# An LSTM in overlapping sweeps: the last sweep ends at place 13 in place of 15 and is compared there with the third sweep

## The chip, the cores and the metric

One Trainium2 chip; the kernel runs as the same program on 8 of its NeuronCores, each on 4 of the 32 rows of the batch, without any exchange between them. The metric is the device time of one execution in microseconds (us), that of the slowest core. The engines of a core are TensorE (PE; PEld is its loading of weights), VectorE (DVE), ScalarE (ACT), GpSimd (POOL) and SyncE (SP, which issues the DMAs).

## What is computed

An LSTM over 256 time steps, with width 256, and its input added to its output:

```python
xW = jnp.einsum('ntd,dg->ntg', x, Wx) + b
def step(carry, xw_t):
    prev_h, prev_c = carry
    a = xw_t + prev_h @ Wh
    i, f, o = sigmoid(a[:, :H]), sigmoid(a[:, H:2*H]), sigmoid(a[:, 2*H:3*H])
    g = tanh(a[:, 3*H:])
    next_c = f * prev_c + i * g
    next_h = o * jnp.tanh(next_c)
    return ((next_h, next_c), next_h)
_, hs = jax.lax.scan(step, (h0, 0), swapaxes(xW, 0, 1))
return x + swapaxes(hs, 0, 1)
```

x is (32, 256, 256), Wx and Wh are (256, 1024), all float32.

## The kernel before

**Sweeps.** The 256 time steps of a batch row are cut into 16 segments of 16 places. A core works on all 16 segments of its 4 rows side by side: 64 columns (COLS). One step of the program moves all 64 columns on by one place. A segment doesn't know the state that its predecessor ends with, so the program sweeps over the places several times, each sweep beginning with the states with which the sweep before ended, shifted by one segment (`s.opens`, L791). PLAN (L63) has four sweeps: places 8 to 15 from a zero state, then three times places 0 to 15: 56 steps, t = 0 to 55. The first sweep and places 0 to 11 of the second are coarse (f16 states and weights, coarse projections); the rest is exact: the state enters as an f16 state `h_hat` of an earlier sweep plus the difference `delta` to it. The third sweep is t = 24 to 39, the last one t = 40 to 55.

**The check.** The result of the last sweep is right if the last two sweeps end with the same states. After the last step VectorE compares cells and states of place 15 between the sweeps, against 2^-19 either way (L925 to L941; the cells of the sweep before were copied by GpSimd into `c_before`, L418 to L420), and the largest deltas of the last sweep against 2^-10 (L933). TensorE counts the agreeing partitions column by column with one matmul (L708), VectorE takes the least count (L943), and all engines read this verdict (`leave_if_agreed`, L333 to L338): with 128 they leave, with less they run a general path of 16 further sweeps, 256 exact steps (`GENERAL`, L64; the `REST` list).

**One exact step.** TensorE (`run`, L628 to L646) waits for the two halves of `delta`, makes 16 matmuls on it with the f16 weights (L617 by way of `recur`), which end the three banks of gates, and then prepares the next step (`inject`, L589 to L611): for each bank two matmuls that bring in the projection of the input (L605) and a share of 32 matmuls on `h_hat` (L617). Two sets of banks alternate. ScalarE (L460 to L476) makes the gates for each half: sigmoid of i and f (L465), tanh of g (L467), then sigmoid of o (L470), and, when the cells are there, their tanh (L474); after a step whose state a later sweep needs, it renews `h_hat` (L457). VectorE (`run`, L788 on) forms for each half the product of f and the cell (`forget`, L798) and of i and g (`enter`, L803), their sum as the new cell (`next_c`, L809), the state (L753) and its delta (L764). After places 3, 7, 11 and 14 of the last sweep it searches the largest delta of up to four places (`largest_delta`, L767, L772). At t = 40 `next_c` also waits for GpSimd's copies (L806, L807).

**Output.** In the last sweep (`s.last`) GpSimd adds state and input for each place (L380) into `y_sb`, and SyncE (`store_all`, L344 to L349) stores places as `STORE_ENDS` (L158) says, each store when its last place is there: 4, 4, 4, 2, 1 and 1 places. SyncE then waits for the verdict and for the stores.

Every engine has its order written out; nothing is scheduled at run time, and engines wait for each other by semaphores alone.

Of the kernel before, what the change touches and what calls it, by code (L numbers as in the profile page):

```python
# [27 lines left out]
P = 128  # L28
B, T, D, H = 32, 256, 256, 256
GATES = 4  # L30
ROWS = B // CORES
SEGMENTS = 16
SEG_LEN = T // SEGMENTS
# [24 lines left out]
DELTA_CHUNK = 4  # L58
DELTA_CHUNKS = SEG_LEN // DELTA_CHUNK

PLAN = [(HALF, SEG_LEN), (0, 3 * SEG_LEN // 4), (0, 0), (0, 0)]  # L63
GENERAL = [(0, 0)] * SEGMENTS  # L64

# [4 lines left out]
class Step:  # L70


    def __init__(self, t, sweep, place, kind, opens, last):
        self.t, self.sweep, self.place = t, sweep, place
        self.kind = kind
        self.coarse = kind == COARSE_STEP
        self.opens = opens
        self.last = last
        self.fresh = False
        self.h_count = 0  # L80
        self.hat_count = 0
        self.hat_needed = 0
        self.bank_set = 0


def steps_of(plan, t0, sweep0, general):
    flat = [(n, place) for n, (first, _) in enumerate(plan) for place in range(first, SEG_LEN)]
    steps = []
    for at, (n, place) in enumerate(flat):
        kind = GENERAL_STEP if general else COARSE_STEP if place < plan[n][1] else DELTA_STEP  # L90
# [11 lines left out]
for s in MAIN[ALL_FULL:]:  # L102
    s.bank_set = (s.t - ALL_FULL) % 2
LAST_SWEEP = len(PLAN) - 1
EXACT = [s for s in MAIN + REST if not s.fresh]
for number, s in enumerate(EXACT):
# [50 lines left out]
COARSE_FROM = {1: (range(REGIONS), FEW), HALF // 2: (range(REGIONS), REST_OF_HALF), HALF: (LATER_COARSE, WHOLE)}  # L157
STORE_ENDS = (4, 8, 12, 14, 15, 16)  # L158


def lstm_residual(nc, x, h0, Wx, Wh, bias, eye, out):
    ctx = ExitStack()
    with ctx:
        def sb(name, shape, dt=F32):
            return ctx.enter_context(nc.sbuf_tensor(name, shape, dt))

        def sem(name):
            return ctx.enter_context(nc.semaphore(name))
# [49 lines left out]

        c_before = sb("c_before", [P, BLOCKS, COLS])
        apart = sb("apart", [P, 2, BLOCKS, COLS - ROWS])  # L220
        delta_max = sb("delta_max", [P, DELTA_CHUNKS])
        agrees = sb("agrees", [P, 2 * BLOCKS * (COLS - ROWS) + DELTA_CHUNKS], BF16)
        below = sb("below", [P, 2, BLOCKS, COLS - ROWS])
        ones = sb("ones", [P, BANK], BF16)
# [43 lines left out]
        s_lo = [sem(f"h_lo{m}_ready") for m in range(BLOCKS)]  # L268
        s_before = sem("c_before_ready")
        s_y = sem("y_ready")  # L270
# [6 lines left out]
        block = ctx.enter_context(nc.Block())  # L277
        N_STORES = len(STORE_ENDS)

        def own(tile, m):  # L280

            return tile[:, m, ROWS:ROWS + COLS]

        def agrees_of(part):

            size = BLOCKS * (COLS - ROWS)
            return agrees[:, part * size:(part + 1) * size].rearrange("p (m c) -> p m c", m=BLOCKS)
# [54 lines left out]
        @block.sync  # L342
        def _(sp):
            def store_all(y_before):  # L344
                start = 0
                for end in STORE_ENDS:
                    sp.wait_ge(s_y, y_before + end)
                    sp.dma_start(out[:, start:end], y_sb[:, start:end]).then_inc(s_stored, 16)
                    start = end  # L349

            with general_path(sp, "sp"):
                store_all(SEG_LEN)
# [12 lines left out]

            store_all(0)
            leave_if_agreed(sp, "sp")
            sp.wait_ge(s_stored, 16 * N_STORES)


        @block.gpsimd
        def _(pool):
            def run(steps):

                for s in steps:
                    h_of = h_f32[s.sweep % 2][:, s.place]
                    if s.last:
                        pool.wait_ge(s_h[0], s.h_count)
                        pool.wait_ge(s_h[1], s.h_count)
                        nc.gpsimd.tensor_tensor(y_sb[:, s.place], h_of, x_sb[:, s.place], ALU.add).then_inc(s_y, 1)  # L380
# [33 lines left out]
            nc.gpsimd.tensor_tensor(h0_parts[:, 2], h0_rest[:, :], h0_parts[:, 1], ALU.subtract).then_inc(s_h0, 1)  # L414
            last_opens = next(s.t for s in MAIN if s.sweep == LAST_SWEEP)
            run(MAIN[:last_opens])

            for m in range(BLOCKS):  # L418
                pool.wait_ge(s_c[m], last_opens)
                nc.gpsimd.tensor_copy(c_before[:, m], own(c, m)).then_inc(s_before, 1)  # L420
            run(MAIN[last_opens:])
            leave_if_agreed(pool, "pool")
# [4 lines left out]
        def _(act):  # L427
# [32 lines left out]
            def run(steps):  # L460
                for s in steps:
# [10 lines left out]
                    for m in range(BLOCKS):  # L472
                        act.wait_ge(s_c[m], t + 1)
                        nc.scalar.activation(tanh_c[:, m], own(c, m), ACT.Tanh).then_inc(s_tanh_c[m], 1)  # L474
                    if t > 1 and t <= len(MAIN) and MAIN[t - 1].hat_count:
# [239 lines left out]
        def _(dve):  # L715
# [50 lines left out]

            def largest_delta(s):  # L767

                chunk = s.place // DELTA_CHUNK
                for m in range(BLOCKS):  # L770
                    dve.wait_ge(s_hi[m], s.t + 1)
                nc.vector.tensor_reduce(delta_max[:, chunk:chunk + 1],  # L772
                                        delta[:, chunk * DELTA_CHUNK:s.place + 1].rearrange("p l m c -> p (l m c)"),
                                        AX_X, ALU.max, apply_absolute_value=True).then_inc(s_delta_max, 1)
# [13 lines left out]
            def run(steps):  # L788
                for s in steps:
                    t = s.t  # L790
                    state = slice(0, COLS) if s.opens else slice(ROWS, ROWS + COLS)  # L791
                    I, F = range(2)

                    def forget(m):

                        dve.wait_ge(s_sig_if[m], t + 1)
                        dve.wait_ge(s_c[m], t)
                        nc.vector.tensor_tensor(prod[:, m, F], sig_if[:, m, F], c[:, m, state], ALU.mult).then_inc(s_prod[m], 1)  # L798

# [5 lines left out]
                    def next_c(m):  # L805
                        if s.sweep == LAST_SWEEP and s.opens:  # L806
                            dve.wait_ge(s_before, m + 1)  # L807
                        dve.wait_ge(s_prod[m], 2 * t)
                        nc.vector.tensor_tensor(own(c, m), prod[:, m, I], prod[:, m, F], ALU.add).then_inc(s_c[m], 1)  # L809

# [19 lines left out]
                    else:  # L830
# [90 lines left out]

            kept = slice(0, COLS - ROWS)
# [67 lines left out]
```

## Time and profile before

| | us |
|---|---|
| runs: median of 3 (lowest to highest) | 164.79 (164.39 to 165.77) |
| profiled execution: span of the slowest core, from first to last instruction | 162.5 |
| the same, of all 8 cores | 159.9 to 162.5 |
| TensorE busy | 149.4 (92%) |
| VectorE busy | 115.0 (71%) |
| ScalarE busy | 93.7 (58%) |
| GpSimd busy | 17.5 (11%) |

The runs' time also holds what lies around the span. The profile gives no other figure for the profiled execution than its span; the median of the runs is 2.3 us above it. In the rows below, times of instructions are counted from the start of the span on the slowest core. TensorE's matmuls are pipelined and their ends modelled, so that their times overlap. In the page's chain a piece counts from what released it to what it released in turn.

### The profile page before, as it was taken

The page shows a single profiled execution, that of the slowest core. Times are in us where ns is not written, and L with a number is a line of the kernel's source. Part 1 is how long each engine was busy: PE and PEld are TensorE (multiplying, and loading weights), DVE is VectorE, ACT ScalarE, POOL GpSimd, SP SyncE. Part 2 cuts the span into 40 slices and gives each one's busy share as a digit, 9 for nine tenths or more (in the row PEclk, how much of TensorE's full clock was granted, in tenths as well). Part 3 has the DMA queues.
Part 4 walks back from the last instruction along what each step waited for, and adds up shares of the span by engine and source line. Part 5 has one row for each costly group of instructions (what it writes and reads, how often), then busy time and mean ns, then how long its engine had stood idle before and what let it go on. Part 6 is the DMA issues. An engine that isn't in the chain of part 4 may idle for free.

```text
span 162.5 us, 6534 instructions; the slowest of 8 cores (159.9 to 162.5 us)
## 1 busy us (share of the span) xinstructions
PE 149.4 (92%) x2556; PEld 126.1 (78%) x2558; DVE 115.0 (71%) x584; ACT 93.7 (58%) x448; POOL 17.5 (11%) x35
## 2 busy tenths in 40 slices
PE   6289978899999999999899999999999999999970
PEld 2035546568787777789899999999999999999970
DVE  1149679998998978776857666666666676867775
ACT  3030868778778776765655655655654554554550
POOL 6056140000000000000000000000011122122121
PEclk9999999999999999999999999999999999999997
DMA  3898000000000000000000000000000020100110
GB/s 65 187 269 277 12 4 4 0 4 0 0 4 2 4 0 0 6 4 0 6 0 4 4 4 0 4 8 0 4 4 4 2 71 4 65 6 4 71 48 17
DMA packets 2485, 4.75 MB, mean 29 GB/s; under 512 B 528, under 2 KB 1040, under 8 KB 2448
## 3 DMA queue, kind: packets, MB, share of 16 engines
q1 hardware_dynamic: 2448, 4.27, 9.4%
q8 instruction: 22, 0.36, 1.0%
q14 instruction: 15, 0.12, 0.3%
HBM read 3.22 MB, written 1.05 MB: 26 GB/s over the span
## 4 chain that ended last, share of the span: by engine, by line
PE 84%; DVE 8%; issue 5%; ACT 2%; DVEq 0%
PE psum L617 38%; PE psum L605 20%; PE psum L536 17%; PE psum L529 7%; DVE xw_coarse L723 2%; PE psum L560 1%; DVE prod L803 1%; DVE prod L798 1%; ACT sig_if L465 1%; ACT tanh_c L474 1%; DVE x_lo L728 1%; DVE c L809 1%; DVE h_hat L758 1%; DVE ones L716 0%; DVE verdict L943 0%
## 5 line engine op out<-in xcount | busy, mean ns | idle before, releaser
L617 PE MATMUL psum<-h_hat,wh_hi 128*128 128x64 f16 x880 | 56.2, 193 | 1.0 <-DVE h_hat L758 1.0
L465 ACT ACTIVATE sig_if<-psum 128x128 f32<-128x128 f32 x110 | 30.9, 281 | 33.8 <-PE psum L617 33.6
L617 PEld LDWEIGHTS psum<-h_hat,wh_hi 128*128 128x128 f16 x880 | 40.6, 97 | 2.4 <-DVE h_hat L758 1.8
L617 PE MATMUL psum<-h_hat,wh_lo 128*128 128x64 f16 x576 | 42.4, 192 | 0.0
L798 DVE TENSOR_TENSOR prod<-sig_if,c 128x64 f32<-128x64 f32 x110 | 24.6, 224 | 25.0 <-ACT sig_if L465 25.0
L605 PE MATMUL psum<-xw_hi,eye_scaled 128*128 128x192 f32 (+1 forms) x108 | 34.9, 324 | 0.7 <-ACT tanh_g L467 0.7
L474 ACT ACTIVATE tanh_c<-c 128x64 f32<-128x64 f32 x110 | 22.2, 248 | 17.4 <-DVE c L809 17.4
L617 PEld LDWEIGHTS psum<-h_hat,wh_lo 128*128 128x128 f16 x576 | 31.0, 97 | 0.0
L605 PE MATMUL psum<-xw_lo,eye_scaled 128*128 128x192 f32 (+1 forms) x108 | 29.4, 273 | 0.0
L467 ACT ACTIVATE tanh_g<-psum 128x64 f32<-128x64 f32 x110 | 25.5, 232 | 0.0
L803 DVE TENSOR_TENSOR prod<-sig_if,tanh_g 128x64 f32<-128x64 f32 x110 | 24.0, 218 | 0.0
L617 PE MATMUL psum<-delta,wh_hi 128*128 128x64 f16 x560 | 23.9, 193 | 0.0
L605 PEld LDWEIGHTS psum<-xw_hi,eye_scaled 128*128 128x128 f32 x108 | 20.5, 190 | 1.0 <-ACT tanh_g L467 0.6
L617 PEld LDWEIGHTS psum<-delta,wh_hi 128*128 128x128 f16 x560 | 19.8, 97 | 1.6
L536 PE MATMUL psum<-x_hi,wx_hi 128*128 128x512 f32 x64 | 20.6, 421 | 0.3 <-DVE x_hi L840 0.3
L605 PEld LDWEIGHTS psum<-xw_lo,eye_scaled 128*128 128x128 f32 x108 | 20.7, 192 | 0.0
L809 DVE TENSOR_TENSOR c<-prod 128x64 f32<-128x64 f32 x110 | 19.5, 219 | 0.0
L529 PE MATMUL psum<-ones 128*128 128x512 bf16 x40 | 13.5, 499 | 5.6 <-issue 3.7
L753 DVE TENSOR_TENSOR h_f<-sig_o,tanh_c 128x64 f32<-128x64 f32 x72 | 13.4, 225 | 6.5 <-ACT tanh_c L474 6.3
L470 ACT ACTIVATE sig_o<-psum 128x128 f32<-128x128 f32 x55 | 17.2, 312 | 0.0
L529 PEld LDWEIGHTS psum<-ones 128*128 128x128 bf16 x42 | 4.6, 121 | 12.9 <-issue 9.4
L764 DVE SCALAR_TENSOR_TENSOR delta<-h_f,h_hat 128x64 f16<-128x64 f32 x70 | 12.4, 218 | 0.0
(82 smaller groups left out, 164.1 us busy)
## 6 DMA issues: line engine op xcount, KB each, us to landing
wx_raw<-Wx SPq DMA_DIRECT2D x2, 512.0 KB, 8.1
x_sb<-x SPq DMA_DIRECT2D x2, 512.0 KB, 8.1
wh_raw<-Wh SPq DMA_DIRECT2D x4, 256.0 KB, 8.1
y<-y_sb SPq DMA_DIRECT2D x3, 256.0 KB, 2.5
y<-y_sb SPq DMA_DIRECT2D x1, 128.0 KB, 1.9
y<-y_sb SPq DMA_DIRECT2D x2, 64.0 KB, 1.7
eye_sb<-eye SPq DMA_DIRECT2D x1, 64.0 KB, 7.5
bias_sb<-bias SPq DMA_DIRECT2D x1, 4.0 KB, 8.1
```

Of the source, the lines that this page charges most:

```text
L465: nc.scalar.activation(sig_if[:, m].rearrange("p f c -> p (f c)"), gate_psum(s, m)[:, 0:2 * COLS], ACT.Sigmoid, scale=unscale).then_inc(s_ ...
L467: nc.scalar.activation(tanh_g[:, m], gate_psum(s, m)[:, 2 * COLS:3 * COLS], ACT.Tanh, scale=unscale).then_inc(s_tanh_g[m], 1)
L470: nc.scalar.activation(sig_o[:].rearrange("p m c -> p (m c)"), gate_psum(s, BLOCKS)[:, 0:2 * COLS], ACT.Sigmoid, scale=unscale).then_inc(s ...
L474: nc.scalar.activation(tanh_c[:, m], own(c, m), ACT.Tanh).then_inc(s_tanh_c[m], 1)
L529: nc.tensor.matmul(psum[:, 0], ones[:, 0:P], ones[:, :], start=True, stop=True, skip_group_check=True)
L536: return nc.tensor.matmul(to, weights[:, k, r], inputs[:, k, places(half)], start=start, stop=False, skip_group_check=True)
L605: nc.tensor.matmul(gate_psum(s, bank)[:, 0:len(regions) * COLS], eye_part[:, :], part[:, s.place, regions[0]:regions[-1] + 1].rearrange("p ...
L617: done = nc.tensor.matmul(gate_psum(s, bank)[:, at * COLS:(at + 1) * COLS], weights[:, k, r], state[:, k, first:first + COLS], start=False ...
L753: nc.vector.tensor_tensor(h_f32[s.sweep % 2][:, s.place, m], sig_o[:, m], tanh_c[:, m], ALU.mult).then_inc(s_h[m], 1)
L798: nc.vector.tensor_tensor(prod[:, m, F], sig_if[:, m, F], c[:, m, state], ALU.mult).then_inc(s_prod[m], 1)
L803: nc.vector.tensor_tensor(prod[:, m, I], sig_if[:, m, I], tanh_g[:, m], ALU.mult).then_inc(s_prod[m], 1)
L809: nc.vector.tensor_tensor(own(c, m), prod[:, m, I], prod[:, m, F], ALU.add).then_inc(s_c[m], 1)
```

## The change

The last sweep ends at place 13: it has 14 steps, t = 40 to 53, and the program 54. PLAN gets a third entry for each sweep, the place at which it ends. The step of the third sweep at place 13 (t = 37, `MEETS`) writes its cells into a tensor of its own, `c_met`, from which the next step reads them; cells and states of place 13 of the last sweep are compared with it, for all 16 segments (before: 15). Places 14 and 15 of the result are those of the third sweep: GpSimd makes their additions at t = 38 and 39, and they are stored first. A search for the largest delta over places 13 to 15 of the third sweep is made at t = 39; those of the last sweep stand behind places 3, 7, 11 and 12. GpSimd's copies of the cells, and VectorE's waits for them, are gone.

```diff
-DELTA_CHUNKS = SEG_LEN // DELTA_CHUNK
+DELTA_CHUNKS = SEG_LEN // DELTA_CHUNK + 1
-PLAN = [(HALF, SEG_LEN), (0, 3 * SEG_LEN // 4), (0, 0), (0, 0)]
+PLAN = [(HALF, SEG_LEN, SEG_LEN), (0, 3 * SEG_LEN // 4, SEG_LEN), (0, 0, SEG_LEN), (0, 0, SEG_LEN - 2)]
...
-    flat = [(n, place) for n, (first, _) in enumerate(plan) for place in range(first, SEG_LEN)]
+    flat = [(n, place) for n, (first, _, end) in enumerate(plan) for place in range(first, end)]
...
+MEET = PLAN[LAST_SWEEP][2] - 1
+MEETS = next(s for s in MAIN if s.sweep == LAST_SWEEP - 1 and s.place == MEET)
+for s in MAIN[MEETS.t + 1:]:
+    s.output = True
...
-STORE_ENDS = (4, 8, 12, 14, 15, 16)
+STORES = ((14, 16), (0, 4), (4, 8), (8, 12), (12, 13), (13, 14))
...
-        c_before = sb("c_before", [P, BLOCKS, COLS])
-        apart = sb("apart", [P, 2, BLOCKS, COLS - ROWS])
+        c_met = sb("c_met", [P, BLOCKS, ROWS + COLS])
+        apart = sb("apart", [P, 2, BLOCKS, COLS])
...
+        def c_of(s):
+
+            return c_met if s is MEETS else c
...
-                    if s.last:
+                    if s.output:
                         pool.wait_ge(s_h[0], s.h_count)
                         pool.wait_ge(s_h[1], s.h_count)
                         nc.gpsimd.tensor_tensor(y_sb[:, s.place], h_of, x_sb[:, s.place], ALU.add).then_inc(s_y, 1)
...
-            for m in range(BLOCKS):
-                pool.wait_ge(s_c[m], last_opens)
-                nc.gpsimd.tensor_copy(c_before[:, m], own(c, m)).then_inc(s_before, 1)
-            run(MAIN[last_opens:])
+            run(MAIN)
...
-                        nc.scalar.activation(tanh_c[:, m], own(c, m), ACT.Tanh).then_inc(s_tanh_c[m], 1)
+                        nc.scalar.activation(tanh_c[:, m], own(c_of(s), m), ACT.Tanh).then_inc(s_tanh_c[m], 1)
...
+                    c_from = c_met if t == MEETS.t + 1 else c
...
-                        nc.vector.tensor_tensor(prod[:, m, F], sig_if[:, m, F], c[:, m, state], ALU.mult).then_inc(s_prod[m], 1)
+                        nc.vector.tensor_tensor(prod[:, m, F], sig_if[:, m, F], c_from[:, m, state], ALU.mult).then_inc(s_prod[m], 1)
...
-                        if s.sweep == LAST_SWEEP and s.opens:
-                            dve.wait_ge(s_before, m + 1)
+
                         dve.wait_ge(s_prod[m], 2 * t)
-                        nc.vector.tensor_tensor(own(c, m), prod[:, m, I], prod[:, m, F], ALU.add).then_inc(s_c[m], 1)
+                        nc.vector.tensor_tensor(own(c_of(s), m), prod[:, m, I], prod[:, m, F], ALU.add).then_inc(s_c[m], 1)
...
-                    if s.last and (s.place % DELTA_CHUNK == DELTA_CHUNK - 1 or s.place == SEG_LEN - 2):
-                        largest_delta(s)
+                    if s.sweep == LAST_SWEEP - 1 and s.place == SEG_LEN - 1:
+                        largest_delta(s, 0, MEET)
+                    if s.sweep == LAST_SWEEP and (s.place % DELTA_CHUNK == DELTA_CHUNK - 1 or s.place == MEET - 1):
+                        largest_delta(s, 1 + s.place // DELTA_CHUNK, s.place // DELTA_CHUNK * DELTA_CHUNK)
...
-            nc.vector.tensor_tensor(apart[:, 0], c[:, :, ROWS:COLS], c_before[:, :, kept], ALU.subtract).then_inc(s_check, 1)
+            nc.vector.tensor_tensor(apart[:, 0], c[:, :, ROWS:], c_met[:, :, ROWS:], ALU.subtract).then_inc(s_check, 1)
...
-            nc.vector.tensor_tensor(apart[:, 1], h_f32[end.sweep % 2][:, end.place, :, kept],
-                                    h_f32[1 - end.sweep % 2][:, end.place, :, kept], ALU.subtract).then_inc(s_check, 1)
+            nc.vector.tensor_tensor(apart[:, 1], h_f32[end.sweep % 2][:, end.place],
+                                    h_f32[1 - end.sweep % 2][:, end.place], ALU.subtract).then_inc(s_check, 1)
```

`store_all` now goes through the pairs of STORES, each waiting for as many additions as it and the stores before it have places; the general path keeps the old order of stores.

## Rows read from the trace of the kernel before

**Rows 1.** The page's head.
```profile
span 162.5 us, 6534 instructions; the slowest of 8 cores (159.9 to 162.5 us)
```
**Rows 2.** The page's chain that ended last, by engine.
```profile
PE 84%; DVE 8%; issue 5%; ACT 2%; DVEq 0%
```
**Rows 3.** Stretches: length, busy us (instructions) of PE, PEld, DVE, ACT, POOL; PE clock, DMA.
```profile
115.72:118.13 2.41, 2.41 (x58) 2.35 (x55) 1.56 (x11) 1.45 (x8) 0.00 (x0) 1.00 0.00 0
...
120.54:122.99 2.45, 2.45 (x57) 2.34 (x54) 1.66 (x11) 1.50 (x8) 0.04 (x1) 1.00 0.00 0
...
147.22:149.63 2.41, 2.41 (x57) 2.35 (x55) 1.56 (x11) 1.25 (x7) 0.45 (x2) 1.00 0.04 7
149.63:152.09 2.46, 2.46 (x58) 2.35 (x55) 2.17 (x12) 1.25 (x7) 0.45 (x2) 1.00 0.28 107
...
156.91:162.50 5.59, 1.05 (x20) 0.64 (x17) 3.82 (x18) 1.25 (x7) 1.03 (x2) 0.80 0.08 23
```
**Rows 4.** Timeline of one step (t = 51): start, length, engine, line, operation, count, idle before.
```profile
147.22 0.69 PE L617 MATMUL psum<-delta,wh_hi 128*128 128x64 f16 x16
147.66 0.28 ACT L465 ACTIVATE sig_if<-psum 128x128 f32<-128x128 f32 x1 [0.89 <-PE psum L617]
...
147.96 0.23 DVE L798 TENSOR_TENSOR prod<-sig_if,c 128x64 f32<-128x64 f32 x1 [0.67 <-ACT sig_if L465]
...
148.53 0.35 DVE L809 TENSOR_TENSOR c<-prod 128x64 f32<-128x64 f32 x2
...
149.35 0.35 DVE L764 SCALAR_TENSOR_TENSOR delta<-h_f,h_hat 128x64 f16<-128x64 f32 x2
...
149.48 0.22 PE L617 MATMUL psum<-h_hat,wh_lo 128*128 128x64 f16 x2
```
**Rows 5.** Timeline of VectorE at two searches and the first products behind them.
```profile
149.81 0.72 DVE L772 TENSOR_REDUCE delta_max<-delta 128x1 f32<-128x544 f16 x1
150.45 0.22 DVE L798 TENSOR_TENSOR prod<-sig_if,c 128x64 f32<-128x64 f32 x1
...
157.09 0.58 DVE L772 TENSOR_REDUCE delta_max<-delta 128x1 f32<-128x408 f16 x1
157.65 0.22 DVE L798 TENSOR_TENSOR prod<-sig_if,c 128x64 f32<-128x64 f32 x1
```
**Rows 6.** Timeline: GpSimd's copies and an addition, VectorE's cells at t = 40.
```profile
119.71 0.41 POOL L420 COPY c_before<-c 128x64 f32<-128x64 f32 x2 [96.47 <-DVE c L809]
...
121.84 0.41 DVE L809 TENSOR_TENSOR c<-prod 128x64 f32<-128x64 f32 x2
...
147.17 0.45 POOL L380 TENSOR_TENSOR y_sb<-h_f,x_sb 128x128 f32<-128x128 f32 x1 [1.96 <-DVE h_f L753]
```
**Rows 7.** The stores: by size with us to landing; first and last issue.
```profile
y<-y_sb SPq DMA_DIRECT2D x3, 256.0 KB, 2.5
...
y<-y_sb SPq DMA_DIRECT2D x2, 64.0 KB, 1.7
...
L348 SPq DMA_DIRECT2D y<-y_sb x6: 332/333/348, 130.7 to 160.3; - x6
```
**Rows 8.** The tail: VectorE's cell writes grouped (mean ns), then the timeline.
```profile
L809 DVE TENSOR_TENSOR c<-prod 128x64 f32<-128x64 f32 x110 | 19.5, 219 | 0.0
...
158.67 0.28 DVE L925 TENSOR_TENSOR apart<-c,c_before 128x120 f32<-128x120 f32 x1
158.99 0.22 DVE L927 TENSOR_SCALAR below<-apart 128x120 f32<-128x120 f32 x1
...
159.62 0.62 POOL L380 TENSOR_TENSOR y_sb<-h_f,x_sb 128x128 f32<-128x128 f32 x1 [2.31 <-DVE h_f L753]
...
159.97 0.36 DVE L939 TENSOR_SCALAR below<-apart 128x120 f32<-128x120 f32 x1
...
160.70 0.36 PE L708 MATMUL psum<-agrees,ones 128*1 128x244 bf16 x1 [3.10 <-DVE agrees L941]
161.10 0.40 DVE L943 TENSOR_REDUCE verdict<-psum 1x1 int32<-1x244 f32 x1 [0.46 <-PE psum L708]
```

More of the change, by code:

```diff
@@ L58 @@
 DELTA_CHUNK = 4
-DELTA_CHUNKS = SEG_LEN // DELTA_CHUNK
-PLAN = [(HALF, SEG_LEN), (0, 3 * SEG_LEN // 4), (0, 0), (0, 0)]
-GENERAL = [(0, 0)] * SEGMENTS
+DELTA_CHUNKS = SEG_LEN // DELTA_CHUNK + 1
+PLAN = [(HALF, SEG_LEN, SEG_LEN), (0, 3 * SEG_LEN // 4, SEG_LEN), (0, 0, SEG_LEN), (0, 0, SEG_LEN - 2)]
+GENERAL = [(0, 0, SEG_LEN)] * SEGMENTS
 COARSE_STEP, DIRECT_STEP, DELTA_STEP, GENERAL_STEP = range(4)
@@ L77, in __init__ @@
         self.opens = opens
-        self.last = last
+        self.output = last
         self.fresh = False
@@ L157 @@
 COARSE_FROM = {1: (range(REGIONS), FEW), HALF // 2: (range(REGIONS), REST_OF_HALF), HALF: (LATER_COARSE, WHOLE)}
-STORE_ENDS = (4, 8, 12, 14, 15, 16)
+STORES = ((14, 16), (0, 4), (4, 8), (8, 12), (12, 13), (13, 14))
+GENERAL_STORES = ((0, 4), (4, 8), (8, 12), (12, 14), (14, 15), (15, 16))
 def lstm_residual(nc, x, h0, Wx, Wh, bias, eye, out):
@@ L217, in lstm_residual @@
         tanh_c = sb("tanh_c", [P, BLOCKS, COLS])
-        c_before = sb("c_before", [P, BLOCKS, COLS])
-        apart = sb("apart", [P, 2, BLOCKS, COLS - ROWS])
+        c_met = sb("c_met", [P, BLOCKS, ROWS + COLS])
+        apart = sb("apart", [P, 2, BLOCKS, COLS])
         delta_max = sb("delta_max", [P, DELTA_CHUNKS])
-        agrees = sb("agrees", [P, 2 * BLOCKS * (COLS - ROWS) + DELTA_CHUNKS], BF16)
-        below = sb("below", [P, 2, BLOCKS, COLS - ROWS])
+        agrees = sb("agrees", [P, 2 * BLOCKS * COLS + DELTA_CHUNKS], BF16)
+        below = sb("below", [P, 2, BLOCKS, COLS])
         ones = sb("ones", [P, BANK], BF16)
@@ L268, in lstm_residual @@
         s_lo = [sem(f"h_lo{m}_ready") for m in range(BLOCKS)]
-        s_before = sem("c_before_ready")
         s_y = sem("y_ready")
@@ L277, in lstm_residual @@
         block = ctx.enter_context(nc.Block())
-        N_STORES = len(STORE_ENDS)
+        N_STORES = len(STORES)
         def own(tile, m):
             return tile[:, m, ROWS:ROWS + COLS]
+        def c_of(s):
+            return c_met if s is MEETS else c
         def agrees_of(part):
-            size = BLOCKS * (COLS - ROWS)
+            size = BLOCKS * COLS
             return agrees[:, part * size:(part + 1) * size].rearrange("p (m c) -> p m c", m=BLOCKS)
@@ L343, in _, with store_all @@
         def _(sp):
[L344 to L347, printed above, removed]
+            def store_all(stores, y_before):
+                made = y_before
+                for start, end in stores:
+                    made += end - start
+                    sp.wait_ge(s_y, made)
                     sp.dma_start(out[:, start:end], y_sb[:, start:end]).then_inc(s_stored, 16)
-                    start = end
             with general_path(sp, "sp"):
-                store_all(SEG_LEN)
+                store_all(GENERAL_STORES, SEG_LEN)
                 sp.wait_ge(s_stored, 16 * 2 * N_STORES)
@@ L364, in _ @@
             sp.dma_start(x_sb[:, places(0)], x[:, places(0)]).then_inc(s_x[0], 16)
-            store_all(0)
+            store_all(STORES, 0)
             leave_if_agreed(sp, "sp")
@@ L414, in _ @@
             nc.gpsimd.tensor_tensor(h0_parts[:, 2], h0_rest[:, :], h0_parts[:, 1], ALU.subtract).then_inc(s_h0, 1)
-            last_opens = next(s.t for s in MAIN if s.sweep == LAST_SWEEP)
-            run(MAIN[:last_opens])
-            for m in range(BLOCKS):
-                pool.wait_ge(s_c[m], last_opens)
-                nc.gpsimd.tensor_copy(c_before[:, m], own(c, m)).then_inc(s_before, 1)
-            run(MAIN[last_opens:])
+            run(MAIN)
             leave_if_agreed(pool, "pool")
@@ L765, in delta_h, with largest_delta @@
                                                own(h_hat[:, s.place], m), ALU.mult, ALU.subtract).then_inc(s_hi[m], 1)
-            def largest_delta(s):
-                chunk = s.place // DELTA_CHUNK
+            def largest_delta(s, chunk, first):
                 for m in range(BLOCKS):
@@ L772, in largest_delta @@
                 nc.vector.tensor_reduce(delta_max[:, chunk:chunk + 1],
-                                        delta[:, chunk * DELTA_CHUNK:s.place + 1].rearrange("p l m c -> p (l m c)"),
+                                        delta[:, first:s.place + 1].rearrange("p l m c -> p (l m c)"),
                                         AX_X, ALU.max, apply_absolute_value=True).then_inc(s_delta_max, 1)
@@ L919, in _ @@
             run(MAIN[1:])
-            kept = slice(0, COLS - ROWS)
             for m in range(BLOCKS):
                 dve.wait_ge(s_c[m], end.t + 1)
-            nc.vector.tensor_tensor(apart[:, 0], c[:, :, ROWS:COLS], c_before[:, :, kept], ALU.subtract).then_inc(s_check, 1)
+            nc.vector.tensor_tensor(apart[:, 0], c[:, :, ROWS:], c_met[:, :, ROWS:], ALU.subtract).then_inc(s_check, 1)
             dve.wait_ge(s_check, 1)
```

## The prediction

> **What bounds the kernel now.** I read the page's head first, then its chain, then busy time step by step, then single instructions, and last the tail. The head [rows 1] gives the slowest core a span of 162.5 us. The runs' median is 164.79 us, so 2.3 us lie around the span; the profile has no separate figure for that execution's own time, and I carry the 2.3 us over unchanged. In the chain that ended last [rows 2] the reader sees that TensorE holds 84% and VectorE 8%: the kernel is one long row of dependent steps in which TensorE is nearly always the one waited for. So the value of a step is the distance from one step's start to the next, not the busy time of any engine.
>
> That distance is read from the stretches [rows 3]. I cut them where TensorE starts the 16 delta products of a step. A step of the third sweep (115.72 to 118.13) and one of the last sweep (147.22 to 149.63) both last 2.41 us, and TensorE is busy for all of it at full granted clock (1.00). Two exceptions stand there: the step after a full search for the largest delta (149.63 to 152.09) lasts 2.46 us, and step 40 (120.54 to 122.99), which opens the last sweep, 2.45 us.
>
> Inside a step two things end almost together [rows 4]. TensorE starts the delta products at 147.22; ScalarE gets the first gates at 147.66, VectorE forms its first product at 147.96 after 0.67 us of idling, writes the cell at 148.53 and the two deltas from 149.35; TensorE starts the next delta products at 149.63. Meanwhile TensorE's queue is filled with the next step's 38 other matmuls, whose last two start at 149.48 and are modelled to end at 149.70. So the loop through ScalarE and VectorE has next to no slack, and TensorE's own row of 54 matmuls a step (16 on the delta, 32 on the f16 state, 6 that bring in the projections) has none either. A step taken away from the end of this row gives back its full distance, whichever of the two one calls the bound, because both go.
>
> **The change part by part.** Steps are counted t = 0 to 55 before and 0 to 53 after; the last sweep is t = 40 to 55 before and 40 to 53 after, and the compared step of the third sweep (place 13) is t = 37.
>
> *Two steps less.* The last sweep loses places 14 and 15. Its final step has no successor to prepare and is a tail of its own before and after, so what goes is two ordinary distances: 2 x 2.41 = 4.82 us [rows 3].
>
> *Searches for the largest delta.* Before there are four: three over four places (544 values, 0.72 us) and one over three (408 values, 0.58 us) at t = 54. VectorE has a hole of 0.67 us between its last delta and the next first product [rows 4]. The search of 0.72 us starts at 149.81 and does not fit: the first product comes at 150.45, 0.82 us after TensorE's start at 149.63, in place of 0.74 (147.22 to 147.96), and the step is 0.05 us longer [rows 3, 5]. The one of 0.58 us fits: 157.65 is 0.74 us behind 156.91 [rows 3, 5]. After the change there are five: the three long ones stay at t = 43, 47 and 51 and cost the same; a search over three places moves to t = 39, where I take the row of the 0.58 us one at t = 54, cost 0; a new one over a single place at t = 52 has 136 values. By the two sizes shown, (0.72 - 0.58) / 136 values is 1.03 ns a value, so it takes 0.58 - 272 x 1.03 ns = about 0.30 us, inside the 0.67 us hole, cost 0. If the holes did not cover them, the ends are 0.58 + 0.30 = 0.88 us; from below, 0.
>
> *The copies of c.* Before, GpSimd copies the third sweep's last cells at 119.71 (two copies, 0.41 us), and at t = 40 VectorE waits for these before it writes the new cells. The copies are done by 120.12, long before 121.84, so nothing is waited out; but the pair of cell writes takes 0.41 us there and 0.35 elsewhere [rows 4, 6], and this step is 2.45 in place of 2.41 us [rows 3]. The change writes the cells of t = 37 into a tensor of their own (c_met), which t = 38 reads back, so both copies and both waits go: 0.04 us gained, the ends being 0 and 0.06. Writing one tensor and reading another is the same instruction with another address: cost 0.
>
> *GpSimd's additions.* There are 16 before and after. Two of them move to t = 38 and 39, where GpSimd had none but the copies. One takes 0.45 us and starts at 147.17, beside VectorE's second delta and its idle hole [rows 4, 6]. Steps without it (115.72) and with it (147.22) last equally long, 2.41 us [rows 3], so cost 0. Behind a moved addition on GpSimd stands only the next addition, and behind that only the stores.
>
> *Stores.* Six before and after, in the same sizes, the last two again 64 KB [rows 7]; the 128 KB one of places 14 and 15 now leaves first, some 35 us before the end. SyncE's queue holds nothing else then: its next store waits for four more places. The last is issued behind the final addition as before. Cost 0.
>
> *The tail.* From TensorE's last start to the end of the span it is 5.59 us [rows 3] and consists of the final gates, the comparison, the count and the reading of the verdict. The comparison goes from 120 to 128 columns (all 16 segments) and the counted row from 244 to 261. In proportion at most: six comparison instructions of 0.22 to 0.36 us are no more than 2.16 us, of which 6.7% is 0.14, and of count and verdict (0.36 and 0.40) 7% is 0.05 [rows 8]; so the ends are 0 and 0.19. By the two shapes shown (219 ns for 64 columns, 0.28 us for 120) a column costs 1.1 ns, so six times 8 columns is 0.05, with the 0.05 of the count 0.10. I take 0.10.
>
> **Sum.** Step 40 starts at 120.54 in both. -4.82 (two steps) - 0.04 (waits on the copies) + 0 (searches, additions, stores) + 0.10 (tail) = -4.76. The span goes from 162.5 to 157.7 us; the time from 164.79 to 160.0 us, 2.9% less.
>
> **The rivals.**
>
> *GpSimd holds VectorE (C).* In the tail the same comparison over the same shape takes 0.22 us at 158.99 and 0.36 us at 159.97, where GpSimd's last addition runs beside it and takes 0.62 us in place of 0.45 [rows 6, 8]: the two engines do hold each other up. If one of the two moved additions started ahead of a VectorE instruction on the path, and held it for its whole length, that is 0.45 us for each, 0.9 us together: 160.9 us. For it speaks the tail; against it that 14 such additions of the last sweep leave the step at 2.41 us. The Trainium skill has the rule behind this in SBUF — State Buffer, section "Who interferes with whom": a VectorE instruction with two inputs in SBUF and a GpSimd instruction that reads SBUF use one read interface, and the second to issue waits for the whole of the first. By that rule the sum would be -3.9 us; by the rows of the last sweep, where the addition starts behind the second delta and is over before the next product, it is -4.8 us, and those rows I follow.
>
> *The search at t = 39 isn't covered (D).* Step 40 opens the sweep, and in its neighbourhood ScalarE also renews the f16 states. If the hole were shorter there, the search would cost like the long one, 0.05 us, at worst its 0.58 us: 160.1 to 160.6 us. Against it: the first product of step 40 comes 0.74 us behind its start like all others.
>
> *The stores set the end (B).* If the last 64 KB landed late, the span would end with it. It is issued at 160.3 and takes 1.7 us, against a span end of 162.5 [rows 1, 7]. If the 256 KB store ahead of it pushed it to 3.7 us, the end would lie 1.5 us later: 161.5 us. Against it: 256 KB land in 2.5 us, and that store leaves some 5 us ahead of the last.
>
> *The comparison no longer agrees (A), the other side.* The limit for cells and states stays at 2^-19, but two steps fewer have worn off the difference between the sweeps; and the delta limit now also covers places 13 to 15 of the third sweep, where the f16 states still come from the coarser second sweep. If one value in one core is over, the program runs the general path after the verdict: 256 exact steps of again 54 matmuls, at no less than 2.41 us each, so 617 us more, about 780 us or above. It decides at the verdict (161.1 now [rows 8]). No row shows how far below the limits the values lie. For it: both limits are met earlier. Against it: 14 steps of a recurrence that multiplies the cell with a sigmoid each time still lie between the sweeps, where 16 did, so a margin that held with 16 has to be thin to fail with 14.
>
> **How the numbers follow.** A measurement of this kernel tells about 1% (1.65 us) from no change: its three runs spread from 164.39 to 165.77. The forecast, 159.2 to 160.7 us with that spread, has 0.82; C and D together 0.06, B 0.02, any other loss that leaves less than 1.65 us of gain 0.02; a gain some tenths larger 0.04; A 0.04. The range goes from 159.2 (no cost in the tail, and a spread downward of 0.4 us and somewhat more for another slowest core) to 161.4 (0.9 of C and 0.5 of D or of the runs' upward spread): it leaves A out, whose price no range can take in. Faster by over 1%: 0.94, within 1%: 0.02, slower: 0.04.
>
> **What would show it.** Right: 54 steps, the distances still 2.41 us with three of 2.46; step 40 at 2.41; no copies on GpSimd; step 53 starting near 152.0 us; additions at t = 38 and 39 of 0.45 us with those steps at 2.41; a tail of 5.6 to 5.75 us. Wrong: steps 38 to 41 longer than 2.45 us (C or D), SyncE waiting after the verdict (B), or any time of several hundred us (A).

## The result and the profile after

The change takes 160.32 us (median of four runs, 160.09 to 160.91) against 165.1 us for the kernel before on the same chip: ratio 0.9735, 95% interval 0.970 to 0.9769. The medians differ by 4.78 us, by the interval 3.8 to 5.0; the forecast had 4.76. The profiled execution took 160.47 us with a span of 158.7, so 1.8 us lie around it.

The page's head and its chain by engine, beside [rows 1, 2]:

```profile
span 158.7 us, 6276 instructions; the slowest of 8 cores (154.3 to 158.7 us)
...
PE 83%; DVE 9%; issue 5%; ACT 2%; DVEq 0%
```

The chain is what it was. Stretches of the slowest core, cut as in [rows 3] at the starts of the delta products, with the same columns: steps 39 and 40, step 52, and the tail from the start of step 53:

```profile
119.09:121.50 2.41, 2.41 (x58) 2.35 (x55) 1.56 (x11) 1.46 (x8) 0.45 (x2) 1.00 0.03 7
121.50:123.91 2.41, 2.41 (x58) 2.35 (x55) 2.11 (x12) 1.45 (x8) 0.40 (x1) 1.00 0.16 54
...
150.53:152.99 2.46, 2.46 (x58) 2.35 (x55) 2.17 (x12) 1.25 (x7) 0.45 (x2) 1.00 0.28 107
152.99:158.70 5.71, 0.96 (x18) 0.64 (x17) 3.75 (x18) 1.25 (x7) 0.86 (x2) 0.93 0.09 24
```

Step 39 now has one of GpSimd's moved additions (0.45 us) beside it and still lasts 2.41 us. Step 40 has lost its two waits and holds a search more, VectorE is busy for 2.11 us in it instead of 1.66, and it lasts 2.41 instead of 2.45. The step after a search over four places still takes 2.46. From the start of step 40 to the last start it is 152.99 - 121.50 = 31.49 us; before it was 156.91 - 120.54 = 36.37 [rows 3]. So the steps give back 4.88 us. The tail is 5.71 us, 0.12 longer. In all eight cores of both executions the steps of the last sweep are 2.40 to 2.42 us long, but for those behind a search over four places (2.45 to 2.47) and, before, step 40.

The span itself has shrunk by 3.8 us only, and the missing 1.0 us lies ahead of all that: step 40 starts at 121.50 on this core, at 120.54 on the slowest core before. The spans of the cores, which run the same program on data of the same size, show how far their openings differ within one execution:

```profile
core 1: 158.7 us, clock 0.976
core 2: 154.3 us, clock 0.990
```

Step 40 starts at 117.0 us on core 2 and at 121.5 on core 1; in the execution before, it started at 118.1 to 120.5 on the eight cores. Core 1's opening has a lower granted clock (a mean of 0.84 over its first 22 us, so for a part of them the lower of the two levels, 1.2 GHz; it was 1.00 for the slowest core before). Its four pieces of Wh land 9.6 us after their issue instead of 8.1, but the last of them is there at 16.57 us, on the slowest core before at 17.16, so they are not what is late. Nor does the clock explain the spread by itself: cores 2 and 4 both have 1.00 in these 22 us, and their step 40 starts at 117.0 and 120.9. What made the 1.0 us is not shown.

VectorE at the two new searches (timeline, as in [rows 5]): the one over places 13 to 15 and the one over place 12.

```profile
121.69 0.58 DVE L774 TENSOR_REDUCE delta_max<-delta 128x1 f32<-128x408 f16 x1
122.24 0.23 DVE L801 TENSOR_TENSOR prod<-sig_if,c 128x64 f32<-128x64 f32 x1
...
153.17 0.29 DVE L774 TENSOR_REDUCE delta_max<-delta 128x1 f32<-128x136 f16 x1
153.73 0.23 DVE L801 TENSOR_TENSOR prod<-sig_if,c 128x64 f32<-128x64 f32 x1 [0.27 <-ACT sig_if L467]
```

Both first products stand 0.74 us behind their step's start (121.50 and 152.99), as without a search. Behind the first search nothing of the hole is left over: it starts 0.19 us behind the step's start, and its 0.58 us just fit. In the second, 0.27 us are left.

The tail answers to [rows 8]. Timeline of the slowest core, core 1:

```profile
155.72 0.45 POOL L388 TENSOR_TENSOR y_sb<-h_f,x_sb 128x128 f32<-128x128 f32 x1 [2.32 <-DVE h_f L755]
155.76 0.55 DVE L939 TENSOR_TENSOR apart<-h_f,h_f 128x128 f32<-128x128 f32 x1
156.35 0.23 DVE L942 TENSOR_SCALAR below<-apart 128x128 f32<-128x128 f32 x1
...
156.96 0.27 PE L710 MATMUL psum<-agrees,ones 128*1 128x261 bf16 x1 [3.28 <-DVE agrees L944]
157.27 0.42 DVE L946 TENSOR_REDUCE verdict<-psum 1x1 int32<-1x261 f32 x1 [0.36 <-PE psum L710]
```

And the same of core 5:

```profile
154.85 0.64 POOL L388 TENSOR_TENSOR y_sb<-h_f,x_sb 128x128 f32<-128x128 f32 x1 [2.32 <-DVE h_f L755]
154.90 0.28 DVE L939 TENSOR_TENSOR apart<-h_f,h_f 128x128 f32<-128x128 f32 x1
155.22 0.36 DVE L942 TENSOR_SCALAR below<-apart 128x128 f32<-128x128 f32 x1
```

This is new. The difference of the states takes 0.55 us in cores 0 to 4, where GpSimd's addition takes its plain 0.45; in cores 5 to 7 it takes 0.28 us and the addition 0.64, as in all eight cores before (0.28 and 0.62). In either case the addition is recorded some 0.05 us ahead of it, so the recorded starts don't tell which of the two got through first. Below, "the addition came first" stands for the cores in which the difference is held (0.55 us), "second" for the others.

### The profile page after: what moved, and what is told of

Read it like the earlier page. It is cut to its first block, busy times and chain, and to the rows that moved or that the text cites. A ratio compares the mean times of both kernels' runs of the same rounds, so it can differ in the third digit from the quotient of the medians.

```text
span 158.7 us, 6276 instructions; the slowest of 8 cores (154.3 to 158.7 us)
## 1 busy us (share of the span) xinstructions
PE 145.0 (91%) x2450; PEld 121.5 (77%) x2450; DVE 111.8 (70%) x565; ACT 91.2 (57%) x434; POOL 16.9 (11%) x33
## 4 chain that ended last, share of the span: by engine, by line
PE 83%; DVE 9%; issue 5%; ACT 2%; DVEq 0%
PE psum L619 37%; PE psum L607 20%; PE psum L538 18%; PE psum L531 7%; DVE xw_coarse L725 2%; PE psum L562 1%; DVE prod L806 1%; DVE prod L801 1%; ACT sig_if L467 1%; ACT tanh_c L476 1%; DVE x_lo L730 1%; DVE c L811 1%; DVE h_hat L760 1%; DVE ones L718 0%; DVE apart L939 0%
## 5 line engine op out<-in xcount | busy, mean ns | idle before, releaser
L619 PE MATMUL psum<-h_hat,wh_hi 128*128 128x64 f16 x848 | 53.7, 193 | 1.0 <-DVE h_hat L760 1.0
L619 PEld LDWEIGHTS psum<-h_hat,wh_hi 128*128 128x128 f16 x848 | 39.0, 97 | 2.4 <-DVE h_hat L760 1.8
L619 PE MATMUL psum<-h_hat,wh_lo 128*128 128x64 f16 x544 | 40.1, 192 | 0.0
L801 DVE TENSOR_TENSOR prod<-sig_if,c 128x64 f32<-128x64 f32 x104 | 23.2, 223 | 22.7 <-ACT sig_if L467 22.7
L607 PE MATMUL psum<-xw_hi,eye_scaled 128*128 128x192 f32 (+1 forms) x102 | 32.9, 324 | 0.7 <-ACT tanh_g L469 0.7
L476 ACT ACTIVATE tanh_c<-c 128x64 f32<-128x64 f32 x104 | 21.0, 249 | 16.3 <-DVE c L811 16.3
L619 PEld LDWEIGHTS psum<-h_hat,wh_lo 128*128 128x128 f16 x544 | 29.3, 97 | 0.0
L607 PE MATMUL psum<-xw_lo,eye_scaled 128*128 128x192 f32 (+1 forms) x102 | 27.7, 273 | 0.0
L619 PE MATMUL psum<-delta,wh_hi 128*128 128x64 f16 x528 | 22.5, 193 | 0.0
L388 POOL TENSOR_TENSOR y_sb<-h_f,x_sb 128x128 f32<-128x128 f32 x16 | 7.3, 454 | 124.7 <-DVE h_f L755 124.7
```

Of the source, the lines that this page charges most:

```text
L476: nc.scalar.activation(tanh_c[:, m], own(c_of(s), m), ACT.Tanh).then_inc(s_tanh_c[m], 1)
L607: nc.tensor.matmul(gate_psum(s, bank)[:, 0:len(regions) * COLS], eye_part[:, :], part[:, s.place, regions[0]:regions[-1] + 1].rearrange("p ...
L619: done = nc.tensor.matmul(gate_psum(s, bank)[:, at * COLS:(at + 1) * COLS], weights[:, k, r], state[:, k, first:first + COLS], start=False ...
L801: nc.vector.tensor_tensor(prod[:, m, F], sig_if[:, m, F], c_from[:, m, state], ALU.mult).then_inc(s_prod[m], 1)
```

## The experiments

**Only the small edits.** Everything of the change but the two steps and what goes with them (the additions at t = 38 and 39 and the early store of places 14 and 15); `c_met` is zeroed at the start, and there are five searches here too:

```diff
-PLAN = [..., (0, 0, SEG_LEN - 2)]
+PLAN = [..., (0, 0, 16)]
-STORES = ((14, 16), (0, 4), (4, 8), (8, 12), (12, 13), (13, 14))
+STORES = ((0, 4), (4, 8), (8, 12), (12, 14), (14, 15), (15, 16))
+            nc.gpsimd.memset(c_met[:], 0.0).then_inc(s_zero, 1)
```

> All of the change but the two steps: the last sweep ends at place 15 again (56 steps), while the cells of the third sweep's last step go into c_met (zeroed at the start, since step 40 reads its first columns), GpSimd's copies and the waits for them are gone, the comparison takes 128 columns, and there are five searches (the new one over place 15 alone). Theory: only what the prediction calls the small terms is left, -0.04 for the waits and +0.1 to +0.3 for the tail: 0 to 0.3 us above the kernel before, ratio 0.997 to 1.003. Rival (part of the gain came from these edits): 0.5 us or more below the kernel before, ratio 0.997 or less.

Measured: 165.13 us against 164.81, ratio 1.0014, interval 0.9989 to 1.0039. These edits give nothing that shows (0.2 us at most by the interval); the gain is in the two steps.

**Two more steps taken off.** The last sweep ends at place 11:

```diff
-PLAN = [..., (0, 0, SEG_LEN - 2)]
+PLAN = [..., (0, 0, 12)]
-STORES = ((14, 16), (0, 4), (4, 8), (8, 12), (12, 13), (13, 14))
+STORES = ((12, 16), (0, 4), (4, 8), (8, 10), (10, 11), (11, 12))
+SEARCHES = ((2, 11, 13), (2, 14, 15), (3, 0, 3), (3, 4, 7), (3, 8, 10))
```

SEARCHES lists sweep, first and last place of each search (sweeps counted from 0).

> The last sweep ends at place 11 in place of 13, 52 steps; places 12 to 15 of the result come from the third sweep, the search over its deltas is made in two parts (places 11 to 13 and 14 to 15). Theory (each step taken off gives its whole distance of 2.41 us): two more steps give another 4.82 us, so about 155.5 us against 160.3 for the change, 9.6 to 9.7 us below the kernel before. Rival (the gain of the change came from what goes with the first two steps, as the copies, and not from the steps): clearly less than 4 us more. Rival A (comparison fails): one value is over a limit, the general path of 256 steps follows, 617 us or more on top, about 780 us.

Measured: 155.9 us, ratio 0.9473, interval 0.9435 to 0.9511; 4.4 us below the change by the medians, 2.6% of 165 or 4.3 us by the ratios, whose intervals are 0.6 us wide to either side. Four steps give about twice what two give, and this kernel is faster than both kernels of the change. Its trace has the same distances between steps, 2.40 to 2.42 us and twice 2.46, in all eight cores.

**Where the comparison stops agreeing.** The last sweep ends at place 9, and, in a later run, at place 10:

> The last sweep ends at place 9, 50 steps; places 10 to 15 come from the third sweep, searches there over places 9 to 11, 12 to 13 and 14 to 15. If the comparison still agrees: another 4.82 us less, about 150.7 us. If it does not (rival A of the prediction): the span holds the general path, and the run prices it. Estimate from 2.41 us a step: 256 x 2.41 = 617 us more, 765 to 780 us, or above, as that path writes two parts of the state in a row and prepares less ahead.

Measured: 877.87 us. The spans by core:

```profile
core 0: 873.2 us, clock 0.994
...
core 4: 146.0 us, clock 0.983
...
core 7: 876.0 us, clock 0.993
```

Core 4 agreed and left; the seven others ran the general path. Taking core 4's span as what they had done until then, it costs (876.0 - 146.0) / 256 = 2.85 us a step with all that goes with it, not 2.41. Two of its steps on core 7 start 2.78 us apart, and TensorE idles in each behind VectorE's part of the state:

```profile
401.02 0.26 PE L620 MATMUL psum<-h_hi,wh_hi 128*128 128x64 f16 x3 [0.30 <-DVE h_hi L782]
...
403.80 0.26 PE L620 MATMUL psum<-h_hi,wh_hi 128*128 128x64 f16 x3 [0.30 <-DVE h_hi L782]
```

> The last sweep ends at place 10 (51 steps), between place 11, where all cores agreed, and place 9, where seven of eight did not. If the difference of the sweeps shrinks evenly from place to place: some cores in the general path and some not, time about 880 us with fast cores at 148 to 151 us. If all agree: about 153.1 us.

Measured: 883.77 us, with four cores in the general path (875.7 to 881.1 us) and four that left (147.8 to 151.2 us). So on these inputs the change's margin is two places: 11 agrees in all cores, 10 in half of them, 9 in one.

**Which limit fails.** The kernel that ends at place 9, with the limit on the deltas raised:

```diff
-DELTA_LIMIT = 2.0 ** -10 * H_SCALE
+DELTA_LIMIT = 2.0 ** 0 * H_SCALE
```

> The kernel that ends at place 9, with the limit for the deltas set from 2^-10 to 1, so that only the comparison of cells and states can send it into the general path. If the deltas of the third sweep's places 9 to 15 were what failed: no general path, about 150.5 us. If the cells and states at place 9 are still further apart than 2^-19: the general path again in seven of eight cores, about 878 us.

Measured: 877.83 us, again seven cores in the general path. The comparison of cells and states fails there by itself; whether a delta is over its old limit of 2^-10 as well is not shown.

**Copies and waits put back.** GpSimd copies the cells after step 39 and VectorE waits for that at step 40, as before:

```diff
+                pool.wait_ge(s_c[m], last_opens)
+                nc.gpsimd.tensor_copy(c_before[:, m], own(c, m)).then_inc(s_before, 1)
...
+                        if s.sweep == LAST_SWEEP and s.opens:
+                            dve.wait_ge(s_before, m + 1)
```

> The change with GpSimd's two copies of the cells after step 39 and VectorE's two waits for them at step 40 put back (the copies are written and not used). The forecast: the pair of cell writes of step 40 takes 0.41 us in place of 0.35, the step 2.45 us in place of 2.41, all else as after the change. Rival: the copies now stand in GpSimd's queue just ahead of the addition of step 39, which then starts up to 0.4 us later and reaches into step 40, and GpSimd and VectorE hold each other there: step 40 longer by up to 0.4 us.

Timeline of its slowest core around step 40:

```profile
119.86 0.41 POOL L429 COPY c_before<-c 128x64 f32<-128x64 f32 x2 [1.18 <-DVE c L819]
...
120.69 0.69 PE L626 MATMUL psum<-delta,wh_hi 128*128 128x64 f16 x16
...
121.00 0.45 POOL L390 TENSOR_TENSOR y_sb<-h_f,x_sb 128x128 f32<-128x128 f32 x1 [0.73 <-DVE h_f L762]
121.99 0.41 DVE L819 TENSOR_TENSOR c<-prod 128x64 f32<-128x64 f32 x2
...
123.14 0.69 PE L626 MATMUL psum<-delta,wh_hi 128*128 128x64 f16 x16
```

Step 40 takes 2.45 us again and the pair of cell writes 0.41. The rival was right on one point: the addition of step 39 starts 0.31 us behind the step's start (121.00), not 0.05 ahead of it as others do (118.23 and 118.28). But it ends at 121.45, just as VectorE's first product is due (0.74 behind the start is 121.43), and costs nothing that shows: the step has the length that the waits alone explain. The copies were done at 120.27, 1.7 us ahead of the instructions that wait for them: the price is that of two more satisfied waits, 0.06 us on the pair of writes and 0.04 on the step. (One run took 159.7 us; a difference of 0.04 us can't be read from it.)

**The search at t = 39 made twice.**

```diff
+SEARCHES = ((2, 13, 15), (2, 13, 15), (3, 0, 3), (3, 4, 7), (3, 8, 11), (3, 12, 12))
```

> The change with the search over places 13 to 15 at t = 39 made twice (the counted row one wider). Theory (VectorE has a hole of 0.67 us there, and what does not fit is paid in full): the two take about 1.13 us from 0.19 us behind the step's start, the first product of step 40 comes about 1.3 us behind it in place of 0.74, and the step takes about 2.93 us in place of 2.41. Rival (the loop has slack that hides most of it, TensorE's row being the bound): step 40 under 2.6 us.

Timeline of its slowest core:

```profile
121.24 0.69 PE L620 MATMUL psum<-delta,wh_hi 128*128 128x64 f16 x16
...
121.42 1.06 DVE L775 TENSOR_REDUCE delta_max<-delta 128x1 f32<-128x408 f16 x2
122.40 0.22 DVE L802 TENSOR_TENSOR prod<-sig_if,c 128x64 f32<-128x64 f32 x1
...
124.05 0.69 PE L620 MATMUL psum<-delta,wh_hi 128*128 128x64 f16 x16 [0.32 <-DVE delta L767]
```

One run took 160.61 us. The first product comes 1.16 us behind the start, 0.42 later than with one search, and the step takes 124.05 - 121.24 = 2.81 us, 0.40 more. TensorE now idles for 0.32 us behind VectorE's delta. So the slack of the loop is about 0.02 us, and the rival's bound of 2.6 us falls. The expected 2.93 was too high since two searches in a row overlap (1.06 us for both).

**GpSimd's additions beside VectorE's products.** Twelve more additions, at t = 25 to 36:

```diff
+                    if 25 <= s.t < 37:
+                        pool.wait_ge(s_sig_if[0], s.t + 1)
+                        nc.gpsimd.tensor_tensor(scratch[:, s.t - 25], x_sb[:, s.t - 25], x_sb[:, s.t - 24], ALU.add)
```

> The change with twelve more additions on GpSimd, of the size of those of the output, into an unused tensor, at t = 25 to 36, each started by the gates of that step, that is, while VectorE forms its products. If GpSimd gets what they share first and holds it for its whole 0.45 us: steps 25 to 36 longer by up to 0.4 us each, 3 to 5 us in all. If VectorE, whose instructions follow each other without a gap, keeps it: steps stay at 2.41 us and the additions themselves take longer than 0.45 us. Rival C of the prediction is the first case.

Measured: 163.58 us in its one run, about 3.3 us above the change. Timeline of one such step on its slowest core:

```profile
101.56 0.69 PE L623 MATMUL psum<-delta,wh_hi 128*128 128x64 f16 x16 [0.18 <-DVE delta L770]
102.30 0.23 DVE L805 TENSOR_TENSOR prod<-sig_if,c 128x64 f32<-128x64 f32 x1 [0.66 <-ACT sig_if L471]
102.34 0.50 POOL L388 TENSOR_TENSOR scratch<-x_sb 128x128 f32<-128x128 f32 x1 [2.16 <-ACT sig_if L471]
102.44 0.48 DVE L810 TENSOR_TENSOR prod<-sig_if,tanh_g 128x64 f32<-128x64 f32 x1
...
104.22 0.46 PE L623 MATMUL psum<-delta,wh_hi 128*128 128x64 f16 x8 [0.18 <-DVE delta L770]
```

The product that is issued 0.10 us behind the addition's start takes 0.48 us, not 0.22, and the step 104.22 - 101.56 = 2.66 us, 0.25 longer; twelve of these are the 3 us. The mechanism of rival C is real and costs 0.25 us for each addition that gets there first. The change doesn't meet it in its steps. Its moved addition in step 39 starts beside the end of the second delta, takes its plain 0.45 us and is over at 119.49, ahead of the next product:

```profile
119.04 0.45 POOL L388 TENSOR_TENSOR y_sb<-h_f,x_sb 128x128 f32<-128x128 f32 x1 [94.83 <-DVE h_f L755]
...
119.83 0.23 DVE L801 TENSOR_TENSOR prod<-sig_if,c 128x64 f32<-128x64 f32 x1 [0.67 <-ACT sig_if L467]
```

**The tail without GpSimd.** The last addition is left out, so that place 13 of the result is neither added nor stored:

```diff
-                    if s.output:
+                    if s.output and s is not MAIN[-1]:
```

> The change without GpSimd's last addition; place 13 of the output is neither added nor stored (so that stores go by 2, 4, 4, 2, 2, 1 places). Theory (in the tail GpSimd's addition and VectorE's comparison hold each other up): the difference of the states takes 0.28 us in all cores (0.55 in five of them after the change), the comparison behind it 0.23 in all cores (0.36 in the three others), and the verdict comes 0.27 us earlier in the one kind of cores and 0.13 in the other. Rival (0.55 us is the price of 128 columns): 0.55 stays.

Timeline of its slowest core, core 5, whose last step starts at 153.08:

```profile
155.85 0.28 DVE L939 TENSOR_TENSOR apart<-h_f,h_f 128x128 f32<-128x128 f32 x1
156.17 0.23 DVE L942 TENSOR_SCALAR below<-apart 128x128 f32<-128x128 f32 x1
...
156.77 0.27 PE L710 MATMUL psum<-agrees,ones 128*1 128x261 bf16 x1 [3.01 <-DVE agrees L944]
157.08 0.42 DVE L946 TENSOR_REDUCE verdict<-psum 1x1 int32<-1x261 f32 x1 [0.36 <-PE psum L710]
```

One run took 160.3 us. All eight cores show 0.28 and 0.23 us. From the last start to the end of the verdict it is 157.50 - 153.08 = 4.42 us. In the change it is 157.69 - 152.99 = 4.70 on core 1, where the addition came first, and 4.56 on core 5, where it came second; the count takes 0.27 us in all three. So the addition costs the verdict 0.28 or 0.14 us, and 128 columns by themselves explain neither.

**Shorter searches and a tail in another order**, on the kernel that ends at place 11: searches over at most three places, and in the tail the state products and the difference of the states ahead of the small comparisons.

```diff
+SEARCHES = ((2, 11, 13), (2, 14, 15), (3, 0, 2), (3, 3, 5), (3, 6, 8), (3, 9, 10))
...
+            full_h(end, 0)
+            full_h(end, 1)
+            dve.wait_ge(s_check, 1)
             nc.vector.tensor_scalar(below[:, 0], apart[:, 0], TOLERANCE, None, ALU.is_le).then_inc(s_check, 1)
...
```

> The kernel that ends at place 11, with searches over at most three places (so that each fits into the hole) and with the tail in another order: state products right behind the first difference, the difference of the states ahead of the small comparison. Against the run that ended at place 11 without these: three... two steps of 2.46 us become 2.41 (0.10 us), the tail's serial row of VectorE has fewer gaps and GpSimd's last addition comes behind the difference of the states: 0.2 to 0.5 us less from the last step's start to the verdict. Time 155.3 to 155.7 us; ratio to the kernel before about 0.943. Rival (the addition holds one of the later comparisons in place of the difference): no gain in the tail.

Measured: 155.51 us, ratio 0.9436, interval 0.9399 to 0.9473, against 0.9473 without these edits: not told apart. Timeline of the tail on its slowest core, whose last step starts at 147.44:

```profile
149.88 0.29 DVE L935 TENSOR_TENSOR apart<-h_f,h_f 128x128 f32<-128x128 f32 x1
149.92 0.56 POOL L389 TENSOR_TENSOR y_sb<-h_f,x_sb 128x128 f32<-128x128 f32 x1 [2.07 <-DVE h_f L756]
150.09 0.42 DVE L938 TENSOR_SCALAR agrees<-delta_max 128x6 bf16<-128x6 f32 x1
...
151.51 0.42 DVE L946 TENSOR_REDUCE verdict<-psum 1x1 int32<-1x262 f32 x1 [0.47 <-PE psum L711]
```

The difference of the states keeps its 0.29 us in all cores, but the small instruction behind it now takes 0.42 instead of 0.16. The verdict ends 151.93 - 147.44 = 4.49 us behind the last start here, and 4.38 in the cores in which the count takes 0.27 us: 0.3 us earlier than where an addition came first (4.70), 0.2 earlier than where it came second (4.56). The span's end didn't follow: it lies 1.2 to 1.3 us behind the verdict instead of 1.0. The trace shows where that is: in all eight cores the other engines end about 1.0 us behind the verdict as before, VectorE alone passes its last semaphore 0.2 to 0.3 us after them, and the last store has landed long before (at 152.14 on this core, whose span ends at 153.17). Why VectorE is late stays open. Of the two steps of 2.46 us one remains, with 2.47: its search over three places (0.58 us) fits and its first product is on time, but the cell writes behind the products come 0.05 us late, for a reason that isn't shown.

## Why the prediction was right

The forecast held as a whole; one term of the sum and two premises about the span did not, and their errors partly cancelled. That 4.78 us came out where 4.76 was forecast is luck to that digit: the interval is 3.8 to 5.0.

*Two steps less.* Right, and shown twice: the control without the steps gives nothing, two further steps give about as much again. The forecast distances, ten of 2.41 us and three of 2.46, make 31.48 us from step 40 to the last start; it is 31.49.

*Searches.* Right: 0.58 and 0.29 us, both inside the hole, the first with nothing to spare, cost 0. The doubled search shows that this was not slack of the loop but the hole alone: what does not fit is paid almost in full.

*Copies and waits.* Right: 0.04 us, gone with the change and back with the experiment.

*Moved additions and stores.* Right: cost 0 in steps 38 and 39.

*The tail.* This is the term that was off. I had worked out 0.10 us for eight columns more and left GpSimd's part of the tail as it was. By cores with the same length of the count (0.27 us), the verdict came 4.50 us behind the last start before and 4.56 after where the addition came second, so the columns cost 0.06 us. Where the addition came first it is 4.70, another 0.14 us, 0.20 above before. That the slowest core's tail is 0.12 us longer, near the 0.10, is luck: its count took 0.27 us, that of the slowest core before 0.36. The addition came first in five of eight cores, though the two instructions are recorded 0.04 to 0.05 us apart in either case. The edit alone doesn't fix that order: with the same tail it came first in one core of the control and in three of the kernel that ends at place 11. What does is not shown. I had seen the two engines hold each other up in the tail and drew the rival from it for the steps, but not for the tail itself.

*The span.* "Step 40 starts at 120.54 in both" did not hold for the profiled execution: it was 121.50, on another core. With it the span came to 158.7 us, not 157.7. The 2.3 us around the span did not hold either, and not because the change altered them: they set a median of several runs against the span of one execution. In 35 further runs of the kernel before, whose spans are on record, the time is 1.7 to 1.9 us above the span of the slowest core, as in the four of the change (1.8). By that the execution profiled before was itself about 0.5 us shorter than the median. The one miss is 1.0 us up, the other 0.5 down; the time of 160.32 us is 0.3 above the 160.0 forecast.

*The rivals.* C did not happen in the steps; its price is 0.25 us for an addition, not 0.45. D did not happen. B did not happen in the change: the last store landed at 157.83 us on the slowest core, 0.9 ahead of the end. A did not happen at place 13, and the runs say how close it was: two places of margin. Its price, "about 780 us or above", was a lower bound and 100 us short: the forecast's 2.41 us a step has TensorE never waiting, while in the general path it idles 0.30 us a step behind the state; it is 2.85 on average, and the time 878 us.

On C: in every core of the change either VectorE's difference is held (0.55 us) or GpSimd's addition is lengthened (0.64 us), never both. The Trainium skill states in SBUF — State Buffer, section "Who interferes with whom", that the order of issue decides which of two such instructions, both reading SBUF through the shared interface, is blocked. The traces agree where the order is plainer: VectorE's product, recorded 0.10 us behind an added addition, is held, and in the tail in another order the difference, recorded 0.04 us ahead of the addition, keeps its 0.29. In the tail of the change the addition is recorded ahead in both kinds of cores, so there the trace can't tell. They do not agree on how long: the page has the second wait for the whole of the first, while here VectorE's instruction grew by 0.26 us (0.22 to 0.48) beside an addition of 0.50, of which 0.40 were left when it was issued, and by 0.27 (0.28 to 0.55) beside one of 0.45, of which 0.41 were left. GpSimd's recorded spans are rough; the VectorE lengths are the ones to reckon with.

## What to carry to other kernels

In a chain of equal steps a step is worth its distance, read between two starts; a step removed gives that back whole, and a control that makes all the small edits but keeps the steps shows it best. Work can be put beside such a chain free of charge as long as it fits into a hole whose length the trace shows (0.67 us here, of which a search gets 0.55, as it starts 0.19 us into the step: 0.58 just fits, 0.72 and 1.06 do not), and it has to start in it: the same addition on GpSimd costs nothing beside the last write and 0.25 us among the products. An early end that hangs on a comparison has a cliff: here 2.41 us are won for each place down to place 11, and at place 10 the time is more than five times as long, so look for the cliff before choosing the place.

## What I had not expected

- Waits on VectorE for something long fulfilled are not free: a pair of cell writes takes 0.41 us with two more such waits and 0.35 without, and the step is 0.04 us longer.
- Which of two instructions on GpSimd and VectorE is held can differ between cores of one execution with recorded starts 0.05 us apart in all of them, and it decides 0.14 us of the verdict.
- The cliff is not sharp across the cores: eight agree at place 11, four at place 10 and one at place 9.
